# Residual and normalised rows of an attention block: transposed by DMAs of SyncE instead of by TensorE

## The chip, the cores and the metric

The kernel runs on one core of one Trainium2 chip. The metric is the device time of one execution in microseconds; lower is better. The core has TensorE (PE in the profile, with its weight loads as PEld), VectorE (DVE), ScalarE (ACT), GpSimd (POOL) and SyncE (SP), which here only issues DMAs; 16 DMA engines serve all queues.

## The reference, cut to what matters

The layer takes x of 32 blocks of 128 tokens by 512 channels. It computes

```python
x = x + attention(conditioning(x))           # linear attention with relu features, 16 heads
# language adapter, per block of 128 tokens:
h = relu(x @ W1[lang] + b1[lang]);  z = x + h @ W2[lang] + b2[lang]
y = (z - mean(z)) * rsqrt(var(z) + 1e-5) * gamma[lang] + beta[lang]
# mixture of experts on y: router softmax over 8 experts, top 2, capacity 512 per expert and choice
scores = softmax(y @ router_w)
x = x + experts(y, scores) + bias
```

Two intermediate results per block matter here. `x` after the attention (the residual rows) must be multiplied by W1, and `y` (the normalised rows) by the router's weights. Both are computed with tokens on the partitions, and both products need them with channels on the partitions, so each has to be turned: four tiles of 128x128 per block for each of the two.

## The kernel before, in words

The program has three phases: conditioning, attention with adapter and router, and experts. The change is in the second, in `attention_phase`.

The phase goes over 32 blocks, as 8 groups (g) of 4 blocks (b). Each step of its loop is called a slot, and in one slot each engine works on up to four blocks at once: the block (g, b) itself gets its keys and values, block A (one earlier) its attention, block Bb (two earlier) its output projection and adapter, block C (three earlier) its normalisation and router. In the first slot of each group the eight query products of the group are made as well. After the 32 full slots come 3 slots in which only A, Bb and C have work left (`heavy` is false there). Each engine has its own program, written out by hand in program order (`tensor_slot`, `scalar_slot`, `vector_slot`, `pool_slot`, and `sync_slot` with `turn_rows` for SyncE); semaphores tie them together. An engine works through its own list strictly in order, so the order of the lines in these functions is the order of the work.

Matmuls are made in three passes on values split into two float16 halves: the high half is the value rounded to float16 (an ACT copy), the low half the value minus the high half (a DVE subtraction). Names that end in `_hi` and `_lo` are the semaphores of these.

In the kernel before, TensorE multiplies in a slot: the first key half, the kv products of A, the output projection of Bb, the attention of A, the second key half, then `y_transposes` of C (4 transposes of float32 tiles into PSUM bank 6) and `x1_transposes` of Bb (4 into bank 5), the first value half, `route` of C, `adapter_h` of Bb, the second value half, `adapter_out` of Bb, and `count` of C. ScalarE and VectorE split the transposed tiles from PSUM into the halves `yt` and `x1t`. `y_transposes` waits for `y_done`, `x1_transposes` for `x1_done`.

The attention rows `o` already go another way: they are split as rows (`o_rows`) and turned by one transposing DMA of SyncE (`turn_rows`, 512 KB into `ot`), which `att_out` of the next slot waits for. The expert phase turns its gathered rows `e_x_rows` into `e_xs` in the same way, in transposing DMAs of 128 partitions by 1024 float16 each, 256 KB.

After its last slot SyncE issues the first four loads of expert weights (`s_stage`), waits for the routing table `slots`, and loads it; GpSimd then gathers the first expert's tokens.

Of the kernel before, what the change touches and what calls it, by code (L numbers as in the profile page):

```python
# [1147 lines left out]
def attention_phase(nc, ctx, semaphores, table, cond_t, x, WqT, WkT, RF, Wv, Wo, b_out, ffn_bias, lang, A1, A2, rows3,  # L1148
# [8 lines left out]
    def sb(name, shape, dt=F32):  # L1157
        return ctx.enter_context(nc.sbuf_tensor("a_" + name, shape, dt))
# [39 lines left out]
    x1t = sb("x1t", [P, CH, 2, P], F16)  # L1198
# [7 lines left out]
    y = sb("y", [P, 2, E])  # L1206
    yt = sb("yt", [P, 2, E], F16)
# [179 lines left out]
    x1_tr, h_mm, ad_mm, y_tr, route_mm, count_mm = (sem(k, G) for k in ("x1_tr", "h_mm", "ad_mm", "y_tr", "route_mm", "count_mm"))  # L1387
# [47 lines left out]
    def turn_rows(sp, g, b):  # L1435

        A = earlier(g, b, 1)
        if not alive(A):
            return
        ab = A[1] % 2  # L1440
        before_a = earlier(*A, 2)
        if before_a:
            wait(sp, att_mm, before_a[0], before_a[1] + 1)
        else:
            sp.wait_ge(fold_lo.sem, 32)
        wait(sp, o_lo, A[0], A[1] + 1)
        sp.dma_start(ot[:, ab].rearrange("p h k t -> p (h k) t"), o_rows[:, ab].rearrange("p h n -> p (h n)"),
                     transpose=True).then_inc(ot_in[ab].sem, 16)
# [98 lines left out]
    def x1_transposes(pe, t):  # L1547
        g, b = t
        wait(pe, x1_done, g, b + 1)
        for c in range(CH):  # L1550
            last = pe.transpose(bank[5][:, c * P:c * P + P], xr[:, b, c * P:c * P + P], ident)  # L1551
        last.then_inc(x1_tr.sem, 1)

    def adapter_h(pe, t):
        g, b = t
        wait(pe, x1_lo, g, b + 1)
        wait(pe, aw_lo, g, b + 1)
        three_passes(pe, bank[7][:, 0:P], [(lambda h, c=c: aw1[:, c, h, :], lambda h, c=c: x1t[:, c, h, :])
                                           for c in range(CH)]).then_inc(h_mm.sem, 1)
# [9 lines left out]
    def y_transposes(pe, t):  # L1569
        g, b = t  # L1570
        wait(pe, y_done, g, b + 1)
        n1 = earlier_of(t, -1)
        if n1:
            wait(pe, x1_done, n1[0], n1[1] + 1)
        for c in range(CH):
            last = pe.transpose(bank[6][:, c * P:c * P + P], y[:, b % 2, c * P:c * P + P], ident)  # L1576
        last.then_inc(y_tr.sem, 1)

    def route(pe, t):
        g, b = t  # L1580
        wait(pe, yt_lo, g, b + 1)
# [21 lines left out]
    def tensor_slot(pe, g, b, heavy):  # L1603
        A, Bb, C = (earlier(g, b, k) for k in (1, 2, 3))
        A = A if alive(A) else None
        Bb = Bb if alive(Bb) else None
        if heavy:
            k_or_v(pe, g, b, 0)
        if A:
            kv_products(pe, A)  # L1610
        if Bb:
            att_out(pe, Bb)
        if A:
            attend(pe, A)
# [26 lines left out]
    def scalar_slot(act, g, b, heavy):  # L1641
# [63 lines left out]
    def vector_slot(dve, g, b, heavy):  # L1705
# [60 lines left out]
        if A:  # L1766
# [14 lines left out]
        if heavy:
            k_lo_half(1)
        if C:
            link(y_copied, C)
            dve.tensor_tensor(yt[:, 1, :], bank[6][:], yt[:, 0, :], ALU.subtract).then_inc(yt_lo.sem, 1)
        if Bb:
            link(x1_hi, Bb)
            dve.tensor_tensor(x1t[:, :, 1, :], four(bank[5][:]), x1t[:, :, 0, :], ALU.subtract).then_inc(x1_lo.sem, 1)
# [65 lines left out]
    def pool_slot(pool, g, b, heavy):  # L1854
# [38 lines left out]
        if Bb:  # L1893
# [7 lines left out]
            wait(pool, x1_tr, Bb[0], Bb[1] + 1)  # L1901
# [578 lines left out]
```

## Time and profile before

| | |
|---|---|
| median of 3 runs | 2904.96 us (2902.83 to 2905.34) |
| the profiled execution | 2904.06 us |
| its span, first to last instruction | 2902.1 us |
| granted TensorE clock, mean | 0.979 of full speed |
| attention phase, with its weight set-up | about 725 to 1597 us of the span |
| PE busy in it | 837 of 872 us |

The share of busy time is an average over three phases. A change in one slot of the attention phase is read from that slot: which engine is never idle there, and which wait ends last.

### The profile page before, as it was taken

How to read it: one execution, taken by the hardware profiler on the slowest of the kernel's cores; microseconds unless marked ns; L12 is line 12 of the kernel's file. 1: busy time of each engine (PE TensorE's matmuls, PEld its weight loads, DVE VectorE, ACT ScalarE, POOL GpSimd, SP SyncE). 2: the span in 40 equal slices, each digit the busy share in tenths (PEclk: the TensorE clock that was granted, in tenths of full speed). 3: DMA queues.
4: the chain of work that ended last, by engine and by line, in shares of the span. 5: the costliest groups of instructions: out<-in, count | busy, mean ns of one | idle time of the engine just before them, and what ended most of it. 6: DMA issues, size and time to landing. Idle time of an engine off the chain costs nothing.

```text
span 2902.1 us, 50403 instructions
## 1 busy us (share of the span) xinstructions
PE 2763.2 (95%) x19668; PEld 1587.3 (55%) x19668; DVE 1917.4 (66%) x4193; ACT 1196.0 (41%) x2292; POOL 905.8 (31%) x918
## 2 busy tenths in 40 slices
PE   6999999986999999999996699999999999999998
PEld 3444444442555555555553466666666666666665
DVE  6666676664557667666767676677676767666763
ACT  6454444443433323332333444444444444444441
POOL 2555554443035445434544111111011111111100
PEclk9999999998999999999998799999999999999999
DMA  4001110001534435344433544444443444444431
GB/s 176 30 17 43 44 42 32 15 15 43 190 103 128 108 96 151 99 110 113 125 100 117 142 95 107 99 110 104 94 113 85 115 98 106 92 108 99 104 65 15
DMA packets 257244, 264.53 MB, mean 91 GB/s; under 512 B 198864, under 2 KB 199712, under 8 KB 252272
## 3 DMA queue, kind: packets, MB, share of 16 engines
q1 hardware_dynamic: 221072, 170.77, 22.0%
q0 software_dynamic: 26720, 73.76, 10.7%
q10 hardware_dynamic: 9216, 16.78, 1.5%
q8 instruction: 156, 2.56, 0.4%
q14 instruction: 80, 0.66, 0.1%
HBM read 175.24 MB, written 42.34 MB: 75 GB/s over the span
## 4 chain that ended last, share of the span: by engine, by line
PE 68%; DVE 3%; issue 1%; ACT 1%; DMA 1%; POOL 0%; SPq 0%; DVEq 0%; ACTq 0%; POOLq 0%
PE a_bank L88 24%; PE e_bank L2170 20%; PE e_bank L2124 19%; PE a_bank L1516 1%; PE a_bank L1532 1%; DVE s_w L1120 1%; DVE e_ys L2268 1%; PE a_bank L1576 0%; PE a_bank L1280 0%; PE a_bank L1551 0%; PE a_bank L1583 0%; ACT s_w L1106 0%; DVE s_w L1307 0%; DMA e_xs<-e_x_rows 0%; DMA s_w<-in_WkT_dram 0%
## 5 line engine op out<-in xcount | busy, mean ns | idle before, releaser
L2170 PE MATMUL e_bank<-s_w,e_hh 128*128 128x512 f16 x3072 | 725.5, 379 | 1.7 <-DVE e_ys L2268 1.3
L2124 PE MATMUL e_bank<-e_xs,s_w 128*128 128x256 f16 x5376 | 655.8, 274 | 37.5 <-DMA e_xs<-e_x_rows 31.6
L2124 PEld LDWEIGHTS e_bank<-e_xs,s_w 128*128 128x128 f16 x5376 | 527.5, 98 | 185.9 <-DMA e_xs<-e_x_rows 33.8
L2170 PEld LDWEIGHTS e_bank<-s_w,e_hh 128*128 128x128 f16 x3072 | 300.0, 98 | 284.9 <-DVE e_ys L2268 3.3
L88 PE MATMUL a_bank<-s_w 128*128 128x512 f16 x1536 | 341.6, 379 | 2.0 <-DVE s_w_sum_area L1711 2.0
L1141 POOL COPY s_take<-s_slot_sb 128x4 int32<-128x4 int32 x16 | 4.0, 248 | 866.4 <-DVE e_x_rows L2106 863.3
L88 PEld LDWEIGHTS a_bank<-s_w 128*128 128x128 f16 x1536 | 149.0, 98 | 169.6 <-issue 2.4
L2256 DVE CAST e_hh<-e_hf 128x512 f16<-128x512 f32 x256 | 108.7, 425 | 152.8 <-ACT e_hf L2224 89.1
L929 POOL TENSOR_TENSOR c_acc<-c_acc,c_lagged 128x448 f32<-128x448 f32 (+6 forms) x224 | 178.4, 797 | 61.2 <-DVE c_lagged L817 40.5
L2258 DVE TENSOR_TENSOR e_hh<-e_hf,e_hh 128x512 f16<-128x512 f32 x256 | 177.3, 693 | 8.8
L88 PE MATMUL a_bank<-s_stage,s_w 128*128 128x512 f16 x768 | 176.3, 379 | 0.0
L2325 POOL DMA_INDIRECT out_dram<-e_ys,e_give x64 | 101.5, 1586 | 238.6 <-DVE e_ys L2268 224.5
L88 PE MATMUL a_bank<-s_w,a_ot 128*128 128x512 f16 x768 | 173.0, 382 | 0.0
L1120 DVE SCALAR_TENSOR_TENSOR s_w<-s_stage,s_w 128x512 f16<-128x512 f32 (+1 forms) x256 | 148.0, 619 | 11.9 <-ACT s_w L1109 11.9
L1865 POOL TENSOR_TENSOR a_rstd<-a_var_e,a_half_pow 128x1 f32<-128x1 f32 x32 | 33.2, 1037 | 362.9 <-DVE a_var_e L1737 362.9
L2216 ACT ACTIVATE e_p<-e_bank 128x256 f32<-128x256 f32 x128 | 49.2, 384 | 199.1 <-PE e_bank L2124 199.1
L1666 ACT ACTIVATE a_o_rows<-s_xg 128x1024 f16<-128x1024 f32 x32 | 33.8, 1057 | 236.3 <-DVE s_xg L1777 236.3
L2239 ACT ACTIVATE e_hf<-e_pre 128x256 f32<-128x256 f32 x128 | 53.4, 417 | 179.1 <-DVE e_pre L2297 179.1
L2224 ACT ACTIVATE e_hf<-e_pre 128x512 f32<-128x512 f32 x128 | 80.6, 630 | 101.2 <-DVE e_pre L2289 101.2
L88 PEld LDWEIGHTS a_bank<-s_w,a_ot 128*128 128x128 f16 x768 | 72.9, 98 | 85.8 <-issue 2.4
L2289 DVE TENSOR_TENSOR e_pre<-e_bank,e_u 128x256 f32<-128x256 f32 x128 | 54.2, 423 | 95.2 <-PE e_bank L2124 94.3
L1792 DVE SCALAR_TENSOR_TENSOR s_w<-a_bank,s_w 128x512 f16<-128x512 f32 x64 | 44.3, 692 | 107.8 <-ACT s_w L1678 107.8
(277 smaller groups left out, 4665.4 us busy)
## 6 DMA issues: line engine op xcount, KB each, us to landing
s_stage<-in_experts_dram SPq DMA_DIRECT2D x128, 512.0 KB, 4.3
c_xt_in<-in_x_t_dram SPq DMA_DIRECT2D x8, 1024.0 KB, 7.6
c_x_in<-in_x_dram SPq DMA_DIRECT2D x8, 1024.0 KB, 4.7
cond_t<-c_prod_h SPq DMA_DIRECT2D x8, 1024.0 KB, 3.9
s_w<-cond_t SPq DMA_DIRECT2D x32, 256.0 KB, 3.8
a_xr<-in_x_dram SPq DMA_DIRECT2D x32, 256.0 KB, 4.1
out_dram<-a_xo ACTq DMA_DIRECT2D x32, 256.0 KB, 2.1
tokens<-a_y ACTq DMA_DIRECT2D x32, 256.0 KB, 2.4
```

The source lines that it names most:

```text
L88: last = pe.matmul(out, lhs(a), rhs(b), start=(i == 0), stop=(i == n - 1))
L929: pool.tensor_tensor(late, late, blocks(lagged[:, LAG_AT[j]:LAG_AT[j] + LAG_SIZE[j]], L - j), ALU.add).then_inc(sum_done.sem, 1)
L1120: return dve.scalar_tensor_tensor(dst_lo, src, WS, dst_hi, ALU.mult, ALU.subtract)
L2124: last = pe.matmul(out, w1[:, j, a, c, w, :], xs[:, k, b, x, c, :], start=(start and n == 0), stop=(n == 5), skip_group_check=not start)
L2170: last = pe.matmul(bank[4 + q][:], hh[:, f % 4, a, q * P:q * P + P], w2[:, f, w, :], start=(f == 0 and i == 0), stop=(f == FC - 1 and i == 2))
L2216: act.activation(p1[:], chain, ACT.Copy).then_inc(p1_copied.sem, 1)
L2224: act.activation(hf[:, 0, :], pre[:, 0, :], ACT.Gelu_apprx_tanh, scale=1.0 / WS).then_inc(gelu_0.sem, 1)
L2239: act.activation(hf[:, 1, H:E], pre[:, 1, H:E], ACT.Gelu_apprx_tanh, scale=1.0 / WS).then_inc(gelu_22.sem, 1)
L2256: dve.tensor_copy(hh[:, f % 4, 0, :], hf[:, odd, :]).then_inc(h_hi.sem, 1)
L2258: dve.tensor_tensor(hh[:, f % 4, 1, :], hf[:, odd, :], hh[:, f % 4, 0, :], ALU.subtract).then_inc(h_lo.sem, 1)
L2289: dve.tensor_tensor(pre[:, 0, H:E], third, u1[:], ALU.add).then_inc(c12_done.sem, 1)
L2325: pool.indirect_dma_start(out=out, out_offset=bass.IndirectOffsetOnAxis(give[:, k, q:q + 1], 0), in_=ys[:, q, :], in_offset=None, bounds_c ...
```

## The change

The residual rows and the normalised rows are no longer transposed by TensorE. ScalarE and VectorE split them as rows, from SBUF, into `x1_rows` and `y_rows` (in the listings `a_x_rows`, `a_y_rows`), and SyncE turns each with one transposing DMA of 256 KB into `x1t` and `yt`. `adapter_h` waits for the DMA into `x1t`, `route` for the one into `yt`. The orders of ScalarE and VectorE change with it: the halves of `y_rows` come right behind those of `kv` and the first key half; those of `x1_rows` right behind the sum that makes x; and the halves of `o_rows` go behind the second key half. GpSimd's sum `xo` waits for `x1_lo` instead of the transposes. The core of the diff:

```diff
     def turn_rows(sp, g, b):
-        A = earlier(g, b, 1)
-        if not alive(A):
+        A, Bb, C = (t if alive(t) else None for t in (earlier(g, b, k) for k in (1, 2, 3)))
+        if C:
+            before_c = earlier(*C, 1)
+            if before_c:
+                wait(sp, route_mm, before_c[0], before_c[1] + 1)
+            wait(sp, yt_lo, C[0], C[1] + 1)
+            sp.dma_start(yt[:].rearrange("p h (c t) -> p (h c) t", c=CH), y_rows[:].rearrange("p h n -> p (h n)"),
+                         transpose=True).then_inc(yt_in.sem, 16)
+        if Bb:
+            before_b = earlier(*Bb, 1)
+            if before_b:
+                wait(sp, h_mm, before_b[0], before_b[1] + 1)
+            wait(sp, x1_lo, Bb[0], Bb[1] + 1)
+            sp.dma_start(x1t[:].rearrange("p h c t -> p (h c) t"), x1_rows[:].rearrange("p h n -> p (h n)"),
+                         transpose=True).then_inc(x1t_in.sem, 16)
+        if not A:
             return
...
-    def x1_transposes(pe, t):
...
     def adapter_h(pe, t):
-        wait(pe, x1_lo, g, b + 1)
+        wait(pe, x1t_in, g, b + 1)
...
-    def y_transposes(pe, t):
+    def route(pe, t):
-        wait(pe, y_done, g, b + 1)
+        wait(pe, yt_in, g, b + 1)
...
-        if C:
-            y_transposes(pe, C)
-        if Bb:
-            x1_transposes(pe, Bb)
...
+        if C:
+            wait(act, y_done, C[0], C[1] + 1)
...
+            act.activation(y_rows[:, 0, :], y[:, C[1] % 2, :], ACT.Copy).then_inc(y_copied.sem, 1)
+        if Bb:
+            wait(act, x1_done, Bb[0], Bb[1] + 1)
...
+            act.activation(x1_rows[:, 0, :], xr[:, Bb[1], :], ACT.Copy).then_inc(x1_hi.sem, 1)
+        if heavy:
+            k_hi_half(1)
         if A:
...
-        if heavy:
-            k_hi_half(1)
-        if C:
-            wait(act, y_tr, C[0], C[1] + 1)
-            act.activation(yt[:, 0, :], bank[6][:], ACT.Copy).then_inc(y_copied.sem, 1)
-        if Bb:
-            wait(act, x1_tr, Bb[0], Bb[1] + 1)
-            act.activation(x1t[:, :, 0, :], four(bank[5][:]), ACT.Copy).then_inc(x1_hi.sem, 1)
...
-            wait(pool, x1_tr, Bb[0], Bb[1] + 1)
+            wait(pool, x1_lo, Bb[0], Bb[1] + 1)
```

VectorE, one slot of the middle of the phase, from the low half of the kv products (`a_kv`) on. L1785 is the low half of `yt`, L1788 that of `x1t`, L1780 that of `o_rows`, L1777 the attention rows `o` in the tile `s_xg`. Before:

```order
872 L1752 SCALAR_TENSOR_TENSOR a_kv<-a_bank,a_kv 128x4x65 x2
873 L1711 SCALAR_TENSOR_TENSOR s_w_sum_area<-a_bank,s_w_sum_area 128x512
876 L1764 SCALAR_TENSOR_TENSOR a_xr<-a_bank,a_xr 128x512
879 L1774 RECIPROCAL a_nrm<-a_nrm 128x16
880 L1777 TENSOR_TENSOR s_xg<-a_bank,a_nrm 128x7x64 x2
881 L1777 TENSOR_TENSOR s_xg<-a_bank,a_nrm 128x128
882 L1780 TENSOR_TENSOR a_o_rows<-s_xg,a_o_rows 128x1024
883 L1711 SCALAR_TENSOR_TENSOR s_w_sum_area<-a_bank,s_w_sum_area 128x512
884 L1785 TENSOR_TENSOR a_yt<-a_bank,a_yt 128x512
885 L1788 TENSOR_TENSOR a_x1t<-a_bank,a_x1t 128x4x128
886 L1798 TENSOR_REDUCE a_top_raw<-a_bank 128x1
```

The same slot of VectorE with the change:

```order
872 L1757 SCALAR_TENSOR_TENSOR a_kv<-a_bank,a_kv 128x4x65 x2
873 L1716 SCALAR_TENSOR_TENSOR s_w_sum_area<-a_bank,s_w_sum_area 128x512
874 L1763 TENSOR_TENSOR a_y_rows<-a_y,a_y_rows 128x512
877 L1772 SCALAR_TENSOR_TENSOR a_xr<-a_bank,a_xr 128x512
880 L1782 RECIPROCAL a_nrm<-a_nrm 128x16
881 L1785 TENSOR_TENSOR a_x_rows<-a_xr,a_x_rows 128x512
882 L1789 TENSOR_TENSOR s_xg<-a_bank,a_nrm 128x7x64 x2
883 L1789 TENSOR_TENSOR s_xg<-a_bank,a_nrm 128x128
884 L1716 SCALAR_TENSOR_TENSOR s_w_sum_area<-a_bank,s_w_sum_area 128x512
885 L1795 TENSOR_TENSOR a_o_rows<-s_xg,a_o_rows 128x1024
886 L1805 TENSOR_REDUCE a_top_raw<-a_bank 128x1
```

The low half of the normalised rows moves ahead of the sum `a_xr`, that of the residual rows ahead of the attention rows, and that of `o_rows` behind the second key half (the second `s_w_sum_area`).

SyncE, the end of the phase and the first loads for the experts. Before:

```order
140 L1447 DMA_TRANSPOSE a_ot<-a_o_rows 128x16x128
141 L1431 DMA a_xr<-in_x_dram 128x512
142 L1447 DMA_TRANSPOSE a_ot<-a_o_rows 128x16x128 x2
143 L1936 DMA s_stage<-in_experts_dram 128x1024 x4
144 L1939 DMA s_slot_sb<-slots 128x128
```

The same place of SyncE with the change:

```order
200 L1434 DMA a_xr<-in_x_dram 128x512
201 L1446 DMA_TRANSPOSE a_yt<-a_y_rows 128x8x128
202 L1453 DMA_TRANSPOSE a_x1t<-a_x_rows 128x8x128
203 L1464 DMA_TRANSPOSE a_ot<-a_o_rows 128x16x128
204 L1446 DMA_TRANSPOSE a_yt<-a_y_rows 128x8x128
205 L1453 DMA_TRANSPOSE a_x1t<-a_x_rows 128x8x128
206 L1464 DMA_TRANSPOSE a_ot<-a_o_rows 128x16x128
207 L1446 DMA_TRANSPOSE a_yt<-a_y_rows 128x8x128
208 L1453 DMA_TRANSPOSE a_x1t<-a_x_rows 128x8x128
209 L1446 DMA_TRANSPOSE a_yt<-a_y_rows 128x8x128
210 L1943 DMA s_stage<-in_experts_dram 128x1024 x4
211 L1946 DMA s_slot_sb<-slots 128x128
```

SyncE gets two more DMAs in each slot, both ahead of the one for `ot`, and at the end of the phase the loads of the expert weights stand behind the last `yt`.

TensorE, one slot, from the second key half (`s_stage` holds the key weights) on. Before:

```order
740 L88 MATMUL a_bank<-s_stage,s_w 128x512 x12
741 L1576 MATMUL a_bank<-s_ident,a_y 128x128 x4
742 L1551 MATMUL a_bank<-s_ident,a_xr 128x128 x4
743 L88 MATMUL a_bank<-s_w 128x512 x12
744 L1583 MATMUL a_bank<-a_wr_h,a_yt 128x8 x16
745 L88 MATMUL a_bank<-a_x1t,a_aw 128x128 x12
```

The same place of TensorE with the change:

```order
731 L88 MATMUL a_bank<-s_stage,s_w 128x512 x12
732 L88 MATMUL a_bank<-s_w 128x512 x12
733 L1586 MATMUL a_bank<-a_wr_h,a_yt 128x8 x16
734 L88 MATMUL a_bank<-a_x1t,a_aw 128x128 x12
735 L88 MATMUL a_bank<-s_w 128x512 x12
```

The two groups of four transposes are gone; nothing else of TensorE moves.

## Rows read from the trace of the kernel before

**Rows 1.** The page: busy us, share of the span and instructions of each engine.

```profile
PE 2763.2 (95%) x19668; PEld 1587.3 (55%) x19668; DVE 1917.4 (66%) x4193; ACT 1196.0 (41%) x2292; POOL 905.8 (31%) x918
```

**Rows 2.** Stretches: length, busy us by engine (instructions), granted clock, DMA share, GB/s.

```profile
1100.00:1200.00 100.00, 99.98 (x926) 52.07 (x925) 66.15 (x195) 31.94 (x68) 47.84 (x44) 1.00 0.43 112
1560.00:1600.00 40.00, 15.61 (x120) 8.22 (x120) 28.95 (x105) 12.06 (x26) 14.49 (x13) 0.64 0.41 132
```

**Rows 3.** Timeline of TensorE, one slot into the next: start us, us, engine, line, op.

```profile
1109.80 0.60 PE L1576 MATMUL a_bank<-s_ident,a_y 128*128 128x128 f32 x4
1110.23 0.60 PE L1551 MATMUL a_bank<-s_ident,a_xr 128*128 128x128 f32 x4
1110.67 2.75 PE L88 MATMUL a_bank<-s_w 128*128 128x512 f16 x12
...
1113.82 0.84 PE L88 MATMUL a_bank<-a_x1t,a_aw 128*128 128x128 f16 x12
...
1117.74 0.17 PE L1592 MATMUL a_bank<-a_hit_h,a_before 128*128 128x16 f16 x1
...
1121.36 5.35 PE L88 MATMUL a_bank<-s_w,a_ot 128*128 128x512 f16 x24
```

**Rows 4.** Timeline of the same slot on VectorE and SyncE's queue (SPq).

```profile
1106.53 0.69 DVE L1764 SCALAR_TENSOR_TENSOR a_xr<-a_bank,a_xr 128x512 f32<-128x512 f32 x1 [1.40 <-PE a_bank L88]
...
1107.93 1.35 DVE L1777 TENSOR_TENSOR s_xg<-a_bank,a_nrm 128x448 f32<-128x448 f32 x3
...
1110.41 1.56 DVE L1780 TENSOR_TENSOR a_o_rows<-s_xg,a_o_rows 128x1024 f16<-128x1024 f32 x1 [1.12 <-ACT a_o_rows L1666]
...
1112.04 2.25 SPq L1447 DMA_TRANSPOSE a_ot<-a_o_rows  x1
...
1116.99 0.17 DVE L1836 CAST a_hit_h<-a_small 128x16 f16<-128x16 f32 x1
```

**Rows 5.** Tile e_x_rows, expert phase: duration ns min/median/max; last, 256 KB transposing DMAs to landing.

```profile
L2101 ACT ACTIVATE e_x_rows<-s_xg x48: 612/613/629, 1602.7 to 2792.1; 128x512 f16<-128x512 f32 x48
L2106 DVE TENSOR_TENSOR e_x_rows<-s_xg,e_x_rows x48: 679/684/693, 1611.3 to 2794.8; 128x512 f16<-128x512 f32 x48
...
DMA to landing us min/median/max: 3.1/3.3/7.7
```

**Rows 6.** Tile a_ot, 512 KB DMAs to landing: 18 issued 1112 to 1539, then the last (1560.5).

```profile
DMA to landing us min/median/max: 4.3/5.3/6.6
...
DMA to landing us min/median/max: 4.2/4.2/4.2
```

**Rows 7.** Timeline of GpSimd in the slot of rows 3: gathers of adapter weights.

```profile
1107.34 0.97 POOL L1887 DMA_INDIRECT a_aw_raw<-in_A_dram,a_row_now  x1 [0.30 <-DVE a_xr L1764]
1108.61 0.95 POOL L1891 DMA_INDIRECT a_arow<-in_rows_dram,a_row_now  x1 [0.30 <-issue]
```

**Rows 8.** Stretches of that slot, columns as in rows 2.

```profile
1108.00:1110.00 2.00, 2.00 (x12) 1.03 (x10) 1.28 (x3) 0.68 (x1) 1.67 (x3) 1.00 0.69 209
1110.00:1112.00 2.00, 2.00 (x15) 1.28 (x14) 1.59 (x2) 1.83 (x4) 1.89 (x2) 1.00 0.85 283
```

**Rows 9.** Timeline of the end of the phase, all engines.

```profile
1563.04 2.01 SPq L1936 DMA_DIRECT2D s_stage<-in_experts_dram  x4
...
1572.08 0.69 DVE L1764 SCALAR_TENSOR_TENSOR a_xr<-a_bank,a_xr 128x512 f32<-128x512 f32 x1 [0.46 <-PE a_bank L88]
...
1575.55 0.84 PE L88 MATMUL a_bank<-a_x1t,a_aw 128*128 128x128 f16 x12
...
1582.88 0.75 DVE L1746 SCALAR_TENSOR_TENSOR a_y<-a_y,a_rstd,a_arow 128x512 f32<-128x512 f32 x1 [0.47 <-POOL a_rstd L1865]
...
1586.22 0.59 PE L1583 MATMUL a_bank<-a_wr_h,a_yt 128*128 128x8 f16 x16 [1.42 <-DVE a_yt L1785]
...
1589.01 0.61 ACT L1106 ACTIVATE s_w<-s_stage 128x512 f16<-128x512 f32 x1
```

**Rows 10.** Tile e_xs, 1700 to 1704: two transposing DMAs with weight loads right behind.

```profile
DMA to landing us min/median/max: 5.4/5.4/5.4
```

More of the change, by code:

```diff
@@ L1197, in attention_phase @@
     xo = sb("xo", [P, 2, E])
-    x1t = sb("x1t", [P, CH, 2, P], F16)
+    x1_rows = sb("x1_rows", [P, 2, E], F16)
+    x1t = sb("x1t", [P, 2, CH, P], F16)
     aw_raw = sb("aw_raw", [P, E + E + 1])
@@ L1206, in attention_phase @@
     y = sb("y", [P, 2, E])
+    y_rows = sb("y_rows", [P, 2, E], F16)
     yt = sb("yt", [P, 2, E], F16)
@@ L1386, in attention_phase @@
     ot_in = [sem(f"ot_in{i}", G // 2, 16) for i in range(2)]
-    x1_tr, h_mm, ad_mm, y_tr, route_mm, count_mm = (sem(k, G) for k in ("x1_tr", "h_mm", "ad_mm", "y_tr", "route_mm", "count_mm"))
+    h_mm, ad_mm, route_mm, count_mm = (sem(k, G) for k in ("h_mm", "ad_mm", "route_mm", "count_mm"))
+    x1t_in, yt_in = sem("x1t_in", G, 16), sem("yt_in", G, 16)
     q_hi, k_hi, v_hi, kv_hi, o_hi = sem("q_hi", HP), sem("k_hi", 2 * G), sem("v_hi", 2 * G), sem("kv_hi", 2 * G), sem("o_hi", G)
@@ L1545, in att_out @@
                                       for k in range(HP)]).then_inc(att_mm.sem, 1)
-    def x1_transposes(pe, t):
[L1548 to L1552, printed above, removed]
     def adapter_h(pe, t):
         g, b = t
-        wait(pe, x1_lo, g, b + 1)
+        wait(pe, x1t_in, g, b + 1)
         wait(pe, aw_lo, g, b + 1)
-        three_passes(pe, bank[7][:, 0:P], [(lambda h, c=c: aw1[:, c, h, :], lambda h, c=c: x1t[:, c, h, :])
+        three_passes(pe, bank[7][:, 0:P], [(lambda h, c=c: aw1[:, c, h, :], lambda h, c=c: x1t[:, h, c, :])
                                            for c in range(CH)]).then_inc(h_mm.sem, 1)
@@ L1574, in y_transposes @@
             wait(pe, x1_done, n1[0], n1[1] + 1)
[L1575 to L1581, printed above, removed]
         for i, (c, (a, w)) in enumerate(itertools.product(range(CH), (*PASSES, (1, 1)))):
@@ L1659, in scalar_slot @@
                                ACT.Copy, scale=1.0 / 16).then_inc(kv_hi.sem, 1)
+        if C:
+            wait(act, y_done, C[0], C[1] + 1)
+            before_c = earlier(*C, 1)
+            if before_c:
+                wait(act, yt_in, before_c[0], before_c[1] + 1)
+            act.activation(y_rows[:, 0, :], y[:, C[1] % 2, :], ACT.Copy).then_inc(y_copied.sem, 1)
+        if Bb:
+            wait(act, x1_done, Bb[0], Bb[1] + 1)
+            before_b = earlier(*Bb, 1)
+            if before_b:
+                wait(act, x1t_in, before_b[0], before_b[1] + 1)
+            act.activation(x1_rows[:, 0, :], xr[:, Bb[1], :], ACT.Copy).then_inc(x1_hi.sem, 1)
+        if heavy:
+            k_hi_half(1)
         if A:
@@ L1755, in vector_slot @@
             k_lo_half(0)
+        if C:
+            link(y_copied, C)
+            dve.tensor_tensor(y_rows[:, 1, :], y[:, C[1] % 2, :], y_rows[:, 0, :], ALU.subtract).then_inc(yt_lo.sem, 1)
         if Bb:
@@ L1774, in vector_slot @@
             dve.reciprocal(nrm[:, ab, :], nrm[:, ab, :]).then_inc(nrm_inv.sem, 1)
+        if Bb:
+            link(x1_hi, Bb)
+            dve.tensor_tensor(x1_rows[:, 1, :], xr[:, Bb[1], :], x1_rows[:, 0, :], ALU.subtract).then_inc(x1_lo.sem, 1)
+        if A:
             link(nrm_inv, A)
@@ L1778, in vector_slot @@
             last.then_inc(o_done.sem, 1)
+        if heavy:
+            k_lo_half(1)
+        if A:
             link(o_hi, A)
             dve.tensor_tensor(o_rows[:, ab, 1, :], o[:, ab, :], o_rows[:, ab, 0, :], ALU.subtract).then_inc(o_lo.sem, 1)
[L1781 to L1788, printed above, removed]
         if heavy and b == 0:
```

## Prediction, made before the changed kernel was timed

> **What bounds the kernel now.** I read the page's busy shares first: TensorE is busy 95% of the span, the next engine 66% [rows 1]. Then the stretches: in the middle of the attention phase TensorE is busy 99.98 of 100 us at full granted clock, VectorE 66, so work taken from TensorE's list there shortens the phase unless something else comes late. At the end of the phase, 1560 to 1600, it is busy 15.6 of 40 us at a clock of 0.64 [rows 2]: there the chain of the last block counts, not the amount of work. So the change is priced twice, with opposite signs: as work in the full slots, as latency in the last three. A timeline of one slot on all engines gives the slack, and the landing times of like DMAs the new latency.
>
> **The gain in full slots.** The start of the y transposes, of the x transposes and of the next product are 1109.80, 1110.23 and 1110.67 [rows 3]: 0.43 and 0.44 us, 0.87 together (the 0.60 us shown for each overlap with the next). Full slots are 32; 30 of them hold x transposes (from the third on), 29 hold y transposes: 30 x 0.44 + 29 x 0.43 = 25.7 us. ScalarE's and VectorE's splits are not removed, they read SBUF instead of PSUM: in the expert phase this form takes 0.61 us on ScalarE and 0.68 on VectorE [rows 5], on engines with idle time. I book them at nothing where a wait covers them, as follows.
>
> **What comes late next: y.** Its low half (0.68 us) now stands ahead of the sum a_xr, before which VectorE idles 1.40 us [rows 4]; 0.7 is left. Without that cover every slot would pay 0.68. Its DMA can go about 3 us before that sum, and is needed by route, about 7 us later. I see no wait.
>
> **x, the tight one.** The sum ends at 1106.53 + 0.69 = 1107.22 [rows 4]. High half 0.61, low half 0.68 [rows 5], and about 0.03 for each hand-over; the reciprocal in between is over when L1777 starts at 1107.93, so the low half starts at about 1107.9 and ends at 1108.6. SyncE issued 0.07 after the low half of o (1110.41 + 1.56 to 1112.04) [rows 4]: the x DMA goes at 1108.67. adapter_h started at 1113.82 [rows 3] and will start 0.87 earlier, at 1112.95. So the DMA has 4.28 us. A DMA of its size lands after 3.1 us at the least, 3.3 in the median, 7.7 at worst [rows 5]; but here GpSimd's gathers (issued at 1107.34 and 1108.61) run beside it [rows 7], with the DMA engines at a share of 0.69 to 0.85 [rows 8]. The o DMA shows what such company costs: 4.2 us at the end of the phase without gathers, 5.3 in the median and 6.6 at most in the middle [rows 6]. By its ratios x lands after 3.2 x 5.3/4.2 = 4.0 us, at most 3.2 x 6.6/4.2 = 5.0. Mostly in time, now and then 0.7 late. In the first slot of a group the eight query products stand in between, which leaves 30 - 7 = 23 slots exposed. Bounds for the mean stall: 0 and 3.4 us (7.7 each time). I take 0.15, as the median fits and the worst o DMA doesn't: 23 x 0.15 = 3.5 us.
>
> The Trainium skill speaks to this DMA ("DMA: Bandwidth & Descriptors", "Anatomy of one DMA"): about 2.0 us fixed plus bytes at 436 GB/s, an estimate of 2.6 us for 256 KB. The trace's 3.1 is longer, and it decides; by the page x would never be late and the 3.5 us would fall away.
>
> **o and the count.** VectorE's low half of x pushes the attention rows back 0.7 us, and the o halves now wait for the second key half: that is made when the transposes began, at 1109.80 [rows 3], and some 0.15 for the drain; its copy takes 0.6 on ScalarE, like the one of rows 5, then o's high half 1.1, which is what VectorE idled for it [rows 4]; the low half starts near 1111.7 instead of 1110.41 and ends at 1113.3. The DMA into ot goes at 1113.35, lands 5.3 to 6.6 later, by 1120.0; att_out of the next slot started at 1121.36 [rows 3] and will at 1120.5. Fits. The router's chain starts when o's low half is done, at 1113.3 instead of 1113.84, so it is 0.55 earlier; count on TensorE is 0.87 earlier. The last cast ended at 1116.99 + 0.17 = 1117.16 and count began at 1117.74 [rows 3, 4]: slack 0.58 shrinks to about 0.26. Nothing, but not by much.
>
> SyncE's own list: the loads of xr and ct stand behind the o DMA as before, a whole group ahead of their use; the two new issues wait for nothing that comes after them.
>
> **The loss at the end.** In the last slots both conversions of the last block are on the chain. From the end of the sum (1572.77) to adapter_h (1575.55) there are 2.78 us; from the end of y (1583.63) to route (1586.22) 2.59 [rows 9]. Each becomes 0.61 + 0.68 + 0.15 of hand-overs + 3.2 = 4.65: +1.9 and +2.05. Behind the y DMA SyncE at once issues four weight loads of 512 KB, and transposing DMAs with such loads behind them landed after 5.4 us [rows 10]; the middle of 3.2 and 5.4 adds 1.1. TensorE idles longer at a lowered clock: adapter_h 0.84 us there [rows 9] would be about double at half clock, +0.6 with what follows. The first of these slots should give back 0.4, since the route of its block needn't wait behind o's low half. Sum: 1.9 + 2.05 + 1.1 + 0.6 - 0.4 = 5.2 us. The weight loads themselves move from 1563 [rows 9] behind y's last half, to about 1588.4; landing in some 4.5 us they are there about when ScalarE, itself 5 us later than 1589.01 [rows 9], first reads them. Bounds of the end: 3.5 (both land in 3.1, no clock loss) and 10 (y's in 7.7, and the loads late by 2).
>
> The skill's fixed 2.0 us ("DMA: Bandwidth & Descriptors", "Anatomy of one DMA") is a rule against this change wherever the transfer cannot hide. It would give 2.6 us for each landing, and 3.5 instead of 5.2 for this part; no run here shows so short a one.
>
> **The sum** for the profiled execution: 2904.06 - 25.7 + 3.5 + 5.2 = 2887.1. The median of the runs lies 0.9 above the profiled one: 2888.
>
> **Rivals.** (1) *x regularly late.* For: gathers and x start within 2 us of each other, and 7.7 occurs. Against: the o DMA, as exposed, is seldom over 6.6. At 5.0 in every exposed slot the stall is 0.72 x 23 = 16.6 in place of 3.5: 2901. (2) *Slower: the x DMA and the gathers share the engines evenly.* Then it takes about twice 3.2, 6.4: 2.1 x 23 = 48.8, and the time is 2904.96 - 25.7 + 48.8 + 5.2 = 2933. It decides from a mean landing of 4.28 + (25.7 - 5.2)/23 = 5.17 us on. For: the shares of rows 8. Against: o shows a factor of 1.26, not 2. (3) *VectorE's count chain becomes the bound:* if o's low half or the router's chain takes 0.5 longer, 0.25 x 27 slots = 7 us: 2895. (4) *The end is dearer,* the weight loads late for ScalarE or the y DMA at 7.7: +5 to +8, 2895. (5) *The transposes' removal doesn't shorten the slot* since their 0.87 us hid something: against it stands that each next product starts the moment they end and none of them waits [rows 3]; near 2912.
>
> **Chances.** Forecast 0.62 (its own range 2882 to 2894); rival 1 0.12; rival 2 0.08; rivals 3 and 4 0.15 together; rival 5 0.03. The range for 8 in 10 runs from 2880 (25.7 gained, 3.5 lost at the end, a little more back in the first slots) to 2901, where rival 1 ends. About 0.2% or 5.8 us is what a measurement of this kernel tells from no change, so faster means below 2899.2: the forecast, most of rivals 3 and 4, a third of rival 1: 0.81. Within: the rest of rival 1 and a bit of 4: 0.09. Slower: rivals 2 and 5: 0.10.
>
> **What would show it.** In the changed profile a middle slot without queries should be 0.7 to 0.87 us shorter, from one att_out to the next; the x DMA should be issued 1.45 us after the sum's end and land in about 4.0; TensorE's waits should name the DMA into x1t, for 1 to 6 us in all, and the count's cast for next to nothing; the y DMA should never be waited for but in the last slots; the stretch from the last key or value product to the first expert product should be about 5 us longer. I am wrong if x lands after 5.2 us on average, or if the slot stays at 20.3 with TensorE idle in it.

## The result: slower by 1.4%, and the profile after

The changed kernel takes 2945.17 us (median of 4 runs, 2936.86 to 2957.3), the kernel before 2905.15 (4 runs); the ratio is 1.0143, 95% interval 1.012 to 1.0166. The profiled execution took 2948.24 us, 44.2 more than that of the kernel before. The forecast was 2888, at most 2901.

First the waits in front of TensorE (line, what it waited for: us in all, times, longest):

```profile
PE a_bank L88 <- DMA a_x1t<-a_x_rows: 55.8, 25, 5.2
PE a_bank L1586 <- DMA a_yt<-a_y_rows: 12.3, 3, 9.2
```

The first row is the loss. Two of its 25 waits stand in the last slots (5.15 + 3.50 us); the other 23, 47.1 us, are one in each full slot without query products. Then the steady part as one stretch, from 784 to the count of the last full slot (columns as in [rows 2]). After:

```profile
784.00:1583.00 799.00, 749.99 (x6768) 373.23 (x6768) 551.70 (x1474) 252.09 (x508) 323.81 (x325) 0.98 0.52 126
```

The same work in the kernel before:

```profile
784.00:1545.00 761.00, 760.11 (x7004) 394.45 (x7004) 503.29 (x1476) 244.62 (x509) 351.19 (x325) 1.00 0.42 112
```

The part is 38 us longer. TensorE stands still for 49.0 us of it instead of 0.9. It is busy 10.1 us less, where the removed transposes are 25.7: the missing 15.6 us are for the most part products at half the granted clock behind the longer stops (seven stretches of clock 0.5, 34 us in all, TensorE busy in some 29 of them, which lose half: about 14.5). So 48.1 - 10.1 = 38.0. Two such places on TensorE: the adapter product, 0.84 us in [rows 3], takes 1.46; and behind a stop of 2.07 us the value product that follows, 2.75 in [rows 3], takes 4.44:

```profile
1046.80 0.84 PE L88 MATMUL a_bank<-a_x1t,a_aw 128*128 128x128 f16 x12 [2.07 <-DMA a_x1t<-a_x_rows]
1047.48 4.44 PE L88 MATMUL a_bank<-s_w 128*128 128x512 f16 x12
...
1257.04 1.46 PE L88 MATMUL a_bank<-a_x1t,a_aw 128*128 128x128 f16 x12 [2.92 <-DMA a_x1t<-a_x_rows]
```

Now one slot of after on all engines; it answers to [rows 3, 4, 7]:

```profile
1144.70 0.69 DVE L1772 SCALAR_TENSOR_TENSOR a_xr<-a_bank,a_xr 128x512 f32<-128x512 f32 x1 [0.94 <-PE a_bank L88]
...
1146.09 0.69 DVE L1785 TENSOR_TENSOR a_x_rows<-a_xr,a_x_rows 128x512 f16<-128x512 f32 x1
...
1146.85 1.23 SPq L1453 DMA_TRANSPOSE a_x1t<-a_x_rows  x1
1147.02 0.95 POOL L1898 DMA_INDIRECT a_arow<-in_rows_dram,a_row_now  x1 [0.30 <-DVE a_x_rows L1785]
...
1147.99 1.28 POOL L1904 TENSOR_TENSOR a_r<-a_xr,a_arow 128x512 f32<-128x512 f32 x1
...
1149.22 1.27 POOL L1909 TENSOR_TENSOR a_xo<-a_xr,a_bias_rows 128x512 f32<-128x512 f32 x1
1149.74 3.05 DVE L1795 TENSOR_TENSOR a_o_rows<-s_xg,a_o_rows 128x1024 f16<-128x1024 f32 x1 [0.25 <-ACT a_o_rows L1679]
1150.45 1.25 POOL L1914 TENSOR_TENSOR a_xr<-a_xr,a_b_out_rows 128x512 f32<-128x512 f32 x1
...
1152.64 0.84 PE L88 MATMUL a_bank<-a_x1t,a_aw 128*128 128x128 f16 x12 [1.54 <-DMA a_x1t<-a_x_rows]
```

Two things are to be seen. The x DMA is issued at 1146.85, 1.46 us behind the end of the sum, and 0.17 us behind it GpSimd starts the gather of the wide rows `arow` (128 x 1536 fp32); the product waits until 1152.64. And VectorE's low half of o takes 3.05 us where it took 1.56 [rows 4]: it lies beside GpSimd's three sums, which now run back to back. Landing of the x DMA (tile a_x_rows, 860 to 1520, min/median/max):

```profile
DMA to landing us min/median/max: 4.8/5.8/13.4
```

The end of the phase, TensorE; it answers to [rows 9]:

```profile
1593.54 0.56 PE L1586 MATMUL a_bank<-a_wr_h,a_yt 128*128 128x8 f16 x16 [1.26 <-DMA a_yt<-a_y_rows]
1599.25 1.46 PE L88 MATMUL a_bank<-a_x1t,a_aw 128*128 128x128 f16 x12 [5.15 <-DMA a_x1t<-a_x_rows]
...
1616.78 1.46 PE L88 MATMUL a_bank<-a_x1t,a_aw 128*128 128x128 f16 x12 [3.50 <-DMA a_x1t<-a_x_rows]
...
1630.23 0.59 PE L1586 MATMUL a_bank<-a_wr_h,a_yt 128*128 128x8 f16 x16 [9.21 <-DMA a_yt<-a_y_rows]
...
1633.29 0.20 PE L1595 MATMUL a_bank<-a_hit_h,a_before 128*128 128x16 f16 x1 [2.47 <-DVE a_hit_h L1843]
```

From the last full slot's count to this one it took 50.41 us (1582.88 to 1633.29), before 44.54 (1544.74 to 1589.28): 5.9 longer. From there to the first expert product nothing changed (26.06 and 26.04).

### The profile page after: what moved, and what is told of

It is laid out like the page before. It is cut to its first block, busy times and chain, and to the rows that moved or that the text cites. A ratio compares the mean times of both kernels' runs of the same rounds, so it can differ in the third digit from the quotient of the medians.

```text
span 2946.5 us, 50079 instructions
## 1 busy us (share of the span) xinstructions
PE 2749.5 (93%) x19412; PEld 1562.9 (53%) x19412; DVE 1967.2 (67%) x4193; ACT 1204.2 (41%) x2292; POOL 877.4 (30%) x918
## 4 chain that ended last, share of the span: by engine, by line
PE 61%; DMA 6%; DVE 5%; issue 2%; ACT 1%; POOL 0%; SPq 0%; DVEq 0%; ACTq 0%; POOLq 0%
PE e_bank L2177 20%; PE a_bank L88 20%; PE e_bank L2131 19%; DMA a_x1t<-a_x_rows 5%; PE a_bank L1533 1%; PE a_bank L1549 1%; DVE a_o_rows L1795 1%; DVE s_w L1120 1%; DVE e_ys L2275 1%; DVE a_x_rows L1785 1%; PE a_bank L1282 0%; ACT s_w L1106 0%; DVE s_w L1309 0%; DMA s_w<-in_WkT_dram 0%; DMA e_xs<-e_x_rows 0%
## 5 line engine op out<-in xcount | busy, mean ns | idle before, releaser
L88 PE MATMUL a_bank<-s_w 128*128 128x512 f16 x1536 | 354.6, 388 | 3.5 <-DVE s_w_sum_area L1716 1.9
L88 PEld LDWEIGHTS a_bank<-s_stage,s_w 128*128 128x128 f16 x768 | 70.4, 97 | 78.2
L1799 DVE SCALAR_TENSOR_TENSOR s_w<-a_bank,s_w 128x512 f16<-128x512 f32 x64 | 44.2, 690 | 98.1 <-ACT s_w L1683 98.1
```

The source lines that it names most:

```text
L88: last = pe.matmul(out, lhs(a), rhs(b), start=(i == 0), stop=(i == n - 1))
```

## The experiments

In all of them x is the residual rows, y the normalised rows, and "gathers" are GpSimd's three indirect loads (two of adapter weights, then `arow`). Each ratio is to the kernel before on the same chip; times of different versions were in part taken on different chips, so differences of a few us between them are not exact. "Exposed" slots are those without query products between the x DMA and the adapter product.

### Each half of the change alone

y only: the diff of the change without the lines on `x1_rows`, `x1t_in` and with `x1_transposes` kept.

> The normalised rows alone go by DMA; the residual rows are still transposed by TensorE, in the order of the kernel before. Theory A (the loss of the full change is the x DMA, late at adapter_h because GpSimd's gathers share the DMA engines with it; y is never late in a full slot): 29 x 0.43 = 12.5 us gained in the full slots and about 2 to 4 lost in the last ones, 2894 to 2897. Theory B (any transposing DMA added to SyncE's list slows the slot, through the queue or through the o DMA): no gain in the full slots, 2905 or more. In both the TensorE waits for the DMA into yt stay in the last three slots.

Measured 3010.48 us, ratio 1.037 (1.0352 to 1.0387), in the wide range of Theory B, whose mechanism the runs below rule out. TensorE waited 59.7 us in 23 times for VectorE's low half of x and 16.5 us for the low half of the keys, and its mean granted clock fell from 0.979 to 0.964. One slot:

```profile
1142.78 1.29 POOL L1900 TENSOR_TENSOR a_r<-a_xr,a_arow 128x512 f32<-128x512 f32 x1
...
1143.27 4.33 DVE L1786 TENSOR_TENSOR a_o_rows<-s_xg,a_o_rows 128x1024 f16<-128x1024 f32 x1 [1.12 <-ACT a_o_rows L1672]
1144.01 1.28 POOL L1905 TENSOR_TENSOR a_xo<-a_xr,a_bias_rows 128x512 f32<-128x512 f32 x1
1145.24 1.27 POOL L1910 TENSOR_TENSOR a_xr<-a_xr,a_b_out_rows 128x512 f32<-128x512 f32 x1
...
1148.86 1.46 PE L88 MATMUL a_bank<-a_x1t,a_aw 128*128 128x128 f16 x12 [2.63 <-DVE a_x1t L1791]
```

An instruction of 1.2 us takes 4.33 and ends 1.09 behind the last of the three sums. In the kernel before the second sum waits until TensorE is through with the x transposes, and 0.12 us (median) lie between the first two sums; with the y transposes gone from in front of them the x transposes end earlier, the sums follow each other without a gap, and VectorE no longer gets in. That the sums beside this instruction are the loss is tested below; that the closed gap is what let them hold it off is read from the two traces, not tested by itself. So a change that adds nothing to GpSimd's list, and on VectorE moves one subtraction, lost 107 us.

x only: `y_transposes` kept, x by DMA.

> The residual rows alone go by DMA; the normalised rows are still transposed by TensorE. Theory A: adapter_h comes 0.43 us later than in the full change, so TensorE waits about 1.6 us instead of 2.05 in each of the 23 exposed slots; the gain of 12.9 is outweighed and the time is about 2935 to 2945, and the x DMA still lands after 5.8 us in the median. Theory C (the x DMA is late because the y DMA is in the queue ahead of it): the x DMA lands after 3.3 to 4.0 us and the time is 2892 to 2897.

Measured 3087.98, ratio 1.0645 (1.0613 to 1.0677): waits for the x DMA 102.6 us, for VectorE's low half of y 53.5. Neither theory's range holds it. One slot, and the landing of x (860 to 1520):

```profile
1329.15 0.94 POOL L1896 DMA_INDIRECT a_arow<-in_rows_dram,a_row_now  x1 [0.30 <-issue]
1329.24 1.24 SPq L1445 DMA_TRANSPOSE a_x1t<-a_x_rows  x1
...
1342.43 1.46 PE L88 MATMUL a_bank<-a_x1t,a_aw 128*128 128x128 f16 x12 [6.29 <-DMA a_x1t<-a_x_rows]
...
DMA to landing us min/median/max: 7.3/12.0/15.0
```

The gather of `arow` starts 0.09 us ahead of the x DMA here, and so it does, by 0.08 to 0.12, in 19 of the 20 slots between 860 and 1520; in the full change it is 0.3 behind it in nearly all. What that is worth comes below. The halves are far worse than the whole, and don't add to it.

### The sums moved behind the low half of o

```
         if Bb:                                  # pool_slot, ahead of the sum a_r
+            if A:
+                wait(pool, o_lo, A[0], A[1] + 1)
```

With y only:

> The normalised rows alone by DMA, as in e1, but GpSimd's three sums of a slot (r, xo, xr) wait for the low half of o on VectorE. Theory P (e1 lost because VectorE's low half of o cannot run while GpSimd's three sums run back to back: it took 4.34 us there, 1.55 in the kernel before, and pushed the low half of x and adapter_h behind it): the low half of o takes 1.2 to 1.3 us, TensorE never waits for the low half of x in full slots, and the time is 12.5 us less for the full slots and 3 more for the last, about 2894. Theory Q (the added DMA slows what stands behind it): the low half of o gets shorter and the time stays above 2950.

2897.14 us, ratio 0.9974 (0.9964 to 0.9984): the loss is gone, by this one wait. The same wait in the kernel before:

> The kernel before with the same wait of GpSimd's sums. A control: TensorE is never idle in a full slot, so the low half of o falls from 1.55 to about 1.25 us and the time does not move, 2901 to 2906.

2901.65, ratio 0.999 (0.9981 to 1.0), as expected: the wait by itself is worth nothing much. In the full change:

> The full change, with GpSimd's three sums waiting for the low half of o; its gathers stay where they were. Theory A (the x DMA is late because the gathers share the DMA engines with it): the low half of o falls from 3.18 to about 1.3 us, but the x DMA still lands after 5.5 us or more and TensorE waits 1.5 us or more in each exposed slot: 2930 to 2945. Theory P alone (all of the loss is VectorE held up by GpSimd's sums): the x DMA lands in about 3 us and the time is about 2885.

2989.84, ratio 1.0285 (1.0265 to 1.0304): slower still, and my number was wrong. The low half of o fell to 1.22 us, yet the waits for x rose to 92.5 us. Two slots of it:

```profile
1122.35 1.23 SPq L1453 DMA_TRANSPOSE a_x1t<-a_x_rows  x1
1122.64 0.94 POOL L1898 DMA_INDIRECT a_arow<-in_rows_dram,a_row_now  x1 [0.30 <-issue]
...
1128.07 0.84 PE L88 MATMUL a_bank<-a_x1t,a_aw 128*128 128x128 f16 x12 [1.46 <-DMA a_x1t<-a_x_rows]
...
1143.51 0.94 POOL L1898 DMA_INDIRECT a_arow<-in_rows_dram,a_row_now  x1 [0.30 <-issue]
1143.61 1.23 SPq L1453 DMA_TRANSPOSE a_x1t<-a_x_rows  x1
...
1153.81 1.46 PE L88 MATMUL a_bank<-a_x1t,a_aw 128*128 128x128 f16 x12 [5.94 <-DMA a_x1t<-a_x_rows]
```

The gather starts 0.29 us behind the x DMA in the first and 0.10 ahead of it in the second; from the issue to the product it takes 5.7 and 10.2 us. From 860 to 1510 the 6 exposed slots of the second kind took 10.2 to 14.9 us, the 12 of the first 4.6 to 7.4. The x-only version stands in the second kind almost throughout, which is why it is the slowest of all.

### Is it the o DMA, or the order against the gather?

The three versions here all stand on the one above, with the sums behind the low half of o (2990 us). First, o held until x has landed (`wait(sp, x1t_in, Bb[0], Bb[1] + 1)` ahead of the o DMA):

> The full change with the sums behind the low half of o (2990 us), and the DMA of o held until the DMA of x has landed. In the profile of that version one slot in three had x landing 8 us or more after its issue, with the DMA of o issued 4.2 us behind it and 1.99 of 2 seconds' worth of DMA share moving only 132 GB/s. Theory O (x and o, two transposing DMAs, in each other's way, on top of the gathers): with o held back x lands in 5.7 us at most and the waits of 6 to 8 us go; the time falls to 2930 to 2955 us, about that of the full change. Rival: what lengthens those slots is something else (the gathers alone, or the loads of the next rows behind o); then x still lands in 8 us or more in some slots and the time stays above 2975 us.

2980.2, ratio 1.0275 (1.0248 to 1.0302); x still landed in up to 12.3 us. My theory fell: the o DMA isn't the cause. Here too the order sorts the slots. In the four versions so far (the change, x only, sums moved, o held), the 45 x DMAs with the gather 0.03 to 0.13 us ahead landed in 7.7 to 15.0 us, median 11.8; the 60 with the gather 0.25 to 0.32 us behind in 4.5 to 7.4, median 5.8. Then the order was forced. The `arow` gather always behind x:

```
+            if Bb and heavy:                    # ahead of the arow gather
+                wait(pool, x1_lo, Bb[0], Bb[1] + 1)
+                pool.tensor_tensor(pool_dummy[:, 0:1], pool_dummy[:, 1:2], pool_dummy[:, 1:2], ALU.add)
```

> The full change with the sums behind the low half of o (2990 us), and GpSimd's gather of the wide rows held until the low half of x is done and one small GpSimd operation behind that, so that it always starts just behind the DMA of x. In the traces so far the gather starts 0.3 us behind the DMA of x in most slots, and x then lands in 4.7 to 7.5 us; in the slots where it starts 0.1 us ahead of it x lands in 8.5 to 14.9 us. Theory R (which of the two comes first decides): no slot of the steady part has x landing later than 8 us, the stalls over 5 us are gone, and the time is 2930 to 2950 us. Rival: the long landings come with something else in those slots; some stay above 8 us and the time stays above 2965 us.

2914.13, ratio 1.0036 (1.0022 to 1.005), better than expected. Slot and landing:

```profile
1136.62 1.23 SPq L1453 DMA_TRANSPOSE a_x1t<-a_x_rows  x1
...
1137.36 0.97 POOL L1901 DMA_INDIRECT a_arow<-in_rows_dram,a_row_now  x1 [0.48 <-issue]
...
1140.73 0.83 PE L88 MATMUL a_bank<-a_x1t,a_aw 128*128 128x128 f16 x12
...
DMA to landing us min/median/max: 3.3/3.7/7.0
```

The gather starts 0.74 us behind the x DMA instead of 0.29: x lands in 3.7 us, and 21 of the 23 exposed slots between 805 and 1545 show a wait of 0.6 us or none. Its full slots are still 20.6 us long, not 19.25 as with late gathers (below): with x on time, it is the count's hit row from VectorE that TensorE waits for (25.8 us in 23 times). The reverse, x always behind the gather (SyncE waits until it is issued):

> The same with the order turned round: the DMA of x waits until GpSimd has issued the gather of the wide rows, so it always starts about 1.2 us behind that gather's start. Theory R: x lands in 8 us or more in most slots, TensorE's waits for it sum to over 150 us, and the time is 3020 to 3100 us. Rival: landing stays near 6 us in most slots, and with 1.2 us of later issue the time is 2960 to 3015 us.

3017.61, ratio 1.0394 (1.0377 to 1.0412), between the two ranges; TensorE waited 102.6 us for x, not over 150. The gather is 1.24 us ahead everywhere, and x lands in:

```profile
DMA to landing us min/median/max: 5.8/6.9/7.7
```

Always late, but never 8 or more. So a transfer 0.74 us ahead of the gather is quick (3.7), one 1.24 behind it slow (6.9), and one that starts 0.03 to 0.13 us behind it worst (7.7 to 15.0). That the order decides is shown; why the near tie is worse than coming last is not.

### Without the gathers, and with the gathers late

> The full change, but GpSimd gathers the adapter's weights and rows only for the first group of four blocks; later blocks compute with the weights held then, so the output is not the reference's. Theory A: the x DMA lands after 3.1 to 3.5 us, TensorE hardly waits for it in full slots, its clock stays full, and the time is 2945 less 64, about 2881. Theory C, or a transposing DMA that is slow in itself in this phase: it still lands after 5 us or more, and the time stays above 2930.

2888.68, ratio 0.9951 (0.9934 to 0.9967). This kernel leaves out the gathers from the second group on, so its output is not the reference's. There x lands in (860 to 1520, min/median/max):

```profile
DMA to landing us min/median/max: 3.0/3.0/3.7
```

All three gathers behind the three sums, nothing left out:

```
-        if A:     # gathers
-        if Bb:    # sums a_r, a_xo
-        if heavy: # sum a_xr
+        if Bb:
+        if heavy:
+        if A:
```

> The full change, with GpSimd's three gathers moved behind its three sums of the slot, from about 2 us before the x DMA's landing time to about 5 us after its issue; nothing is left out. Theory A: the x DMA lands after 3.3 to 4 us in the full slots and the wait at adapter_h falls from 2.05 us to 0.3 or less, 2885 to 2900; the gathers then run beside the o DMA and the loads, which have slack, and ScalarE may wait a little for the adapter weights at the slot's end. Theory C: nothing changes, 2940 or more.

2883.02, ratio 0.9925 (0.9908 to 0.9942), just below the range. The steady part, and one slot:

```profile
784.00:1517.00 733.00, 731.10 (x6765) 367.33 (x6766) 520.05 (x1475) 245.45 (x510) 341.34 (x325) 1.00 0.52 136
...
1137.08 1.26 POOL L1884 TENSOR_TENSOR a_r<-a_xr,a_arow 128x512 f32<-128x512 f32 x1 [3.31 <-DVE a_xr L1772]
1137.62 1.27 DVE L1785 TENSOR_TENSOR a_x_rows<-a_xr,a_x_rows 128x512 f16<-128x512 f32 x1 [0.20 <-ACT a_x_rows L1670]
1138.96 1.23 SPq L1453 DMA_TRANSPOSE a_x1t<-a_x_rows  x1
...
1141.27 1.33 DVE L1795 TENSOR_TENSOR a_o_rows<-s_xg,a_o_rows 128x1024 f16<-128x1024 f32 x1 [0.53 <-ACT a_o_rows L1679]
```

x lands in 3.0 us here too, with the y DMA in the queue ahead of it as in the change, so theory C of the runs above falls. The part is 28 us shorter than before, TensorE idle for 1.9: this is the gain that was forecast for the full slots. A slot without query products is 19.25 us from count to count (median; 1107.07 to 1126.33 for one), before 20.28: 1.03 shorter. 0.87 of it are the transposes; most of the rest lies between `route` and `adapter_h`, whose starts are 0.41 apart and were 0.55. The low half of x itself now meets a sum and takes 1.27 instead of 0.69, which it can afford. The same move in the kernel before:

> The kernel before with GpSimd's gathers behind its sums, as in e4. A control: if the gain of e4 comes from the change and not from the order of the gathers, the time stays at 2901 to 2906; if the order alone is worth something, it falls below 2897.

2904.02, ratio 0.9999 (0.999 to 1.0009): what the move gives, it gives only to the change. With y only:

> Only y is turned by a DMA, x by TensorE, with GpSimd's gathers behind its sums, which then start some 3.5 us earlier. Theory: the sums no longer run back to back beside the low half of o, so the loss of the version with y alone (3010 us) is gone: 29 slots shorter by 0.43 us less 1 to 3 us in the last slots, 2891 to 2897 us. The version with x and y by DMA and late gathers (2883 us) would then have 8 to 14 us from x. Rival: if the sums now meet the low half of x or of o elsewhere, TensorE waits for VectorE and the time is above 2905 us.

2897.18, ratio 0.997 (0.9959 to 0.998). Against 2883 for x and y (ratios 0.997 and 0.9925): x by DMA is worth some 13 us, if nothing is in its way.

### Gathers and sums apart

Late gathers move the sums too. With late gathers, but the sums held back beside the low half of o (`wait(pool, k_lo, g, 2 * b + 2)` ahead of them):

> The full change with GpSimd's three gathers behind its three sums, and the sums held until VectorE has finished the second K half, so that they run beside the low half of o. It separates the two things that the version with late gathers changed together. Theory G (the gathers' transfers beside the transfer of x are the loss): x lands in 3.0 to 3.6 us, TensorE waits for it under 5 us in all the full slots, although the low half of o takes 3 to 4.4 us; 2883 to 2895 us. Rival S (what is lost comes from the sums beside VectorE's low half of o): with the low half at 3 to 4.4 us the time stays above 2925 us, whatever x does, and the waits in front of TensorE name VectorE instead of the DMA of x.

2916.39, ratio 1.0038 (1.0024 to 1.0052). Neither theory's range: x lands in 3.0 us, as theory G says, but the count is late. The slot and the wait:

```profile
1135.64 1.26 POOL L1886 TENSOR_TENSOR a_r<-a_xr,a_arow 128x512 f32<-128x512 f32 x1 [6.99 <-DVE s_w_sum_area L1716]
1135.71 2.27 DVE L1795 TENSOR_TENSOR a_o_rows<-s_xg,a_o_rows 128x1024 f16<-128x1024 f32 x1 [0.25 <-ACT a_o_rows L1679]
...
1136.86 2.25 POOL L1891 TENSOR_TENSOR a_xo<-a_xr,a_bias_rows 128x512 f32<-128x512 f32 x1
...
PE a_bank L1595 <- DVE a_hit_h L1843: 18.6, 23, 2.5
```

VectorE ends 1.08 us behind the first sum, and the second sum ends 1.1 behind VectorE: they take turns, each holding the other up whole. The subtraction on `a_ht` in the same slot, which meets a sum too, took 1.26 us instead of 0.29. Medians, us:

| gathers, sums | low half of o | x landing | time |
|---|---|---|---|
| early, beside o (the change) | 3.18 | 5.8 | 2945 |
| early, behind o | 1.22 | 6.1 | 2990 |
| late, beside o | 2.26 | 3.0 | 2916 |
| late, ahead of o | 1.34 | 3.0 | 2883 |

With the sums beside the low half of o, late gathers give 29 us; with the sums clear of it as well, 33 more. The split is rough: the first sum starts 1.6 us ahead of the low half of o in the change and 0.1 ahead in the version with late gathers, so the two meet differently. With the gathers early, freeing o helps nothing, since TensorE waits for x anyway.

Only `arow` late:

> The full change with only the gather of the widest rows (128 x 1536 fp32 into a_arow) behind GpSimd's three sums; the two gathers of the adapter's weights stay where the change has them, ahead of the sums. If the loss goes with the bytes beside the transfer of x, it is mostly gone: x lands in about 4 us, and the time is 2883 to 2897 us. If any gather beside the transfer costs it the same, x lands in 5.5 us or more and the time is above 2925 us.

2909.79, ratio 1.0016 (1.0005 to 1.0026), between the two ranges. Up to 1510 TensorE waits for x 2.2 us in all, so the two smaller gathers hardly delay it. But `arow` now starts 1.0 us ahead of the o DMA (1133.87, 1134.88), TensorE waits 21.6 us for that, and the landing of o is:

```profile
DMA to landing us min/median/max: 6.6/7.4/13.5
```

The collision moved to the next transposing DMA (o landed in 4.3 to 6.6 before [rows 6]). As far as these runs show, it is the widest gather against whichever comes next to it.

### The last slots

x and y by TensorE in the three slots without K and V products, on top of late gathers (`if C and heavy`, `if Bb and heavy` at the new conversions, the old ones under `not heavy`):

> The version with late gathers (2883 us), but in the last three slots, which have no K and V products, x and y are turned by TensorE as in the kernel before. There the waits for y and x of 0.6, 3.9, 4.4 and 9.3 us stand in front of TensorE, and from the count of the last full slot to the last count it took 54.7 us, against 44.5 us in the kernel before. Theory: these slots go back to 44.5 to 47 us, and the time is 2873 to 2877 us. Rival: TensorE at half clock in these slots gives the gain back in its transposes and products; then the time is 2879 to 2884 us.

2884.45 (2879.92 to 2888.29), ratio 0.9927 (0.9911 to 0.9944), just above the rival's range: in the traces 47.73 us from the last full slot's count to the last count instead of 54.66, but the medians don't tell the two versions apart. TensorE waited 3.65 us for the o DMA, beside late gathers. So in these slots the gathers went first again:

```
+        for part in (sums, gathers) if heavy else (gathers, sums):
+            part()
```

> The version with late gathers and with x and y turned by TensorE in the last three slots, but in those slots with the gathers ahead of the sums again, as in the kernel before. In the version without this TensorE waited 3.65 us for the DMA of o in the last slots, which the kernel before does not show. Theory: 1.5 to 3.5 us less there; from the count of the last full slot to the last count 44.5 to 46.5 us instead of 47.7 us, and 2876 to 2881 us. Rival: the end of the phase is not what sets the time of the median run, and the time stays within 0.1% of the version with late gathers alone, run beside it.

> The version with late gathers once more, unchanged, on the same chip as the one with the mended end, since 5 us of 2883 can't be told from runs of different chips: 2880 to 2886 us.

On one chip 2879.98 (2876.24 to 2880.7, ratio 0.9911, 0.9896 to 0.9927) against 2887.3 (2881.99 to 2888.76, ratio 0.9934, 0.992 to 0.9947; forecast 2880 to 2886). The runs of the two don't overlap, though the intervals of their ratios touch. Last full slot's count and last count of the former:

```profile
1516.59 0.17 PE L1624 MATMUL a_bank<-a_hit_h,a_before 128*128 128x16 f16 x1
...
1561.20 0.20 PE L1624 MATMUL a_bank<-a_hit_h,a_before 128*128 128x16 f16 x1 [2.47 <-DVE a_hit_h L1888]
```

44.61 us, as in the kernel before (44.54). This version keeps the gain of the full slots, has no loss at the end, and is 26 us faster than the kernel before on its chip and, across chips, some 65 faster than the change.

## Why the prediction was wrong

- *The gain, 25.7 us:* right, and a little small. With nothing in the way a slot is 1.03 us shorter (0.87 forecast), the steady part 28.
- *When x is issued, 1.45 us behind the sum, and the 4.28 us it has:* right (1.46; in the slot at 1128.07 of the version with the sums moved the product waited 1.46 of 5.72 us, so it had 4.26).
- *The step that failed: x lands after 4.0 us, stall 0.15 x 23 = 3.5 us.* It lands after 5.8 (median; 6.2 in the mean of the exposed slots), the mean stall is 2.05, 47.1 us in all, and some 15 us of half clock come on top, which no term of the sum held. The ratio 5.3/4.2 was taken from the o DMA of [rows 6] as if "with gathers beside it" were one condition. The o DMA went out at 1112.04 [rows 4], 3.4 us behind the `arow` gather of 1108.61 [rows 7], and the one taken as "without gathers" 4.6 us behind its own (1555.90, 1560.5); the x DMA goes out in the same 0.3 us as that gather. The runs with the order forced show what that is worth: 3.7, 5.8 or 6.9 us for the same transfer, by a shift of 0.45 us one way and 1.5 the other. All the rows were there: the new DMA's time of issue, 1108.67, stood in the working 0.06 us beside 1108.61.
- *Rival 2, 2933, with a chance of 0.08:* right in size (2.12 x 23 = 48.8 against 47.1 measured) and in its deciding point, 5.17; half clock makes the rest. The size is in part luck: even sharing would not give 3.7, 6.9 or 12 us by the order of issue, which is what the forced orders and the slots of the near tie show.
- *o and the count fit:* only because x was late. The low half of o took 3.05 to 3.18 where 1.56 was taken over from a slot in which the sums had a gap. With x on time, sums beside that half cost 33 us (2916 against 2883), 1.26 us a slot (20.51 against 19.25). Rival 3 priced the count's chain at 0.25 us a slot.
- *The loss at the end, 5.2:* measured 5.9, right. The 3.5 given beside it for landings of 2.6 us doesn't come out of the same terms: they give 4.0, or 2.9 without the 1.1 for the weight loads.
- *y is waited for only in the last slots:* right.

The Trainium skill has the rule that I passed over ("SBUF — State Buffer", "Who interferes with whom"): VectorE and GpSimd share a port pair by an exclusive lock, and a VectorE instruction with two SBUF inputs contends with a GpSimd one that reads SBUF. The traces agree: 4.33 us with three sums to wait out, 2.27 with one, 1.22 beside none. The change gave the low halves of x and y two SBUF inputs where one was PSUM, and let GpSimd's sums close up. The fixed 2.0 us plus bytes at 436 GB/s of "DMA: Bandwidth & Descriptors", "Anatomy of one DMA", would give 2.6 us as an estimate for x; measured 3.0 at best and 5.8 here. The section gives that fit for DMAs that GpSimd issues, and x is issued by SyncE.

Open: why x just behind the gather is worse than either clear order; and why VectorE gets its turn between two GpSimd sums in some slots and waits for all three in others.

## What to carry to other kernels

Give each new DMA a time of issue to a tenth of a microsecond and lay it beside those of the other queues: a landing time measured 3 us behind a large gather says nothing of one issued with it. Where a wait is removed, ask what it kept apart on the other engines; here the wait for the transposes had held a gap of 0.12 us open between GpSimd's sums, through which, by the traces, VectorE went. And when a half of a change is far worse than the whole, look for an order that shifted, not for a cost.

## What the runs showed of the hardware

- A 256 KB transposing DMA of SyncE landed (medians) in 3.0 us without the gathers, 3.7 with GpSimd's gather of 128 x 1536 fp32 starting 0.74 us behind it, 5.8 at 0.3 behind, 6.9 at 1.24 ahead, and 11.8 (7.7 to 15.0, 45 transfers) with the gather 0.03 to 0.13 ahead.
- VectorE's subtraction of 128 x 1024 with both inputs in SBUF took 1.22 us alone and 4.33 beside three GpSimd sums; it ends 1.1 us behind the last of them. A GpSimd sum of 1.27 us took 2.25 when VectorE got in ahead of it.
- In the steady part of the changed kernel the granted clock was 0.5, in seven stretches of 34 us in all, around the products behind stops of 4.84, 4.64, 3.55, 3.05, 2.92, 2.89 and 2.07 us, and stayed full behind one of 2.97 and all others up to 1.9. The length of the stop alone doesn't decide it. With 48.1 us more of standing still, the products took some 15 us longer in all.
